# Matrix memory by quarters and sparse attention over all tiles, each as one program

## What was changed

`by_parts` goes. Matrix memory becomes one program over 16 tiles, cut into halves for the gates and quarters (four tiles) for the rest; the query-key products are copied from the accumulators to memory by ScalarE, and VectorE's instructions cover a quarter each. The sparse attention gets a function of its own over 16 tiles: the scores and largest values of the second half's tiles are taken within the steps of the first half, the thresholds still by halves, each threshold subtraction stands one step earlier in VectorE's order, and the add to x one step later.

```diff
-    "L2x": lambda c: by_parts(c, 2 * HT, matrix_lstm),
+    "L2x": matrix_lstm,
-    "L3x": lambda c: by_parts(c, 2 * HT, lambda c: attention(c, "L3x", "ctx", mode="sparse", ...)),
+    "L3x": sparse_attention,
...
+def sparse_attention(c):
...
+    STEPS = nt + lag + 5
+    def tile_at(k):
+        if k == half_tiles or not 0 <= k <= nt:
+            return None
+        return k if k < half_tiles else k - 1
+    def scored_at(k):
+        return half_tiles + k if 1 <= k < half_tiles else None
...
         def _(pe):
...
+            for k in range(STEPS):
+                if scored_at(k) is not None:
+                    scores(scored_at(k))
+                if tile_at(k - lag) is not None:
+                    turn_probs(tile_at(k - lag))
+                if tile_at(k - lag - 2) is not None:
+                    turn_output(tile_at(k - lag - 2))
+                if tile_at(k - lag - 1) is not None:
+                    weigh_values(tile_at(k - lag - 1))
+                if tile_at(k - lag - 2) is not None:
+                    project(tile_at(k - lag - 2))
+                if k == HT + 2:
+                    values(2)
+                if k == half_tiles + 1:
+                    count_open_rows(1)
+                if k == half_tiles + 2:
+                    values(3)
...
         def _(v):
...
+            for t in range(half_tiles):
+                largest(t)
+            sum_largest(0)
+            find_thresholds(0)
+            largest(half_tiles)
+            settle_thresholds(0)
+            less_threshold(0)
+            for k in range(STEPS):
+                if tile_at(k - lag - 3) is not None:
+                    add(tile_at(k - lag - 3))
+                if tile_at(k + 1) is not None and k != half_tiles:
+                    if k == half_tiles + 1:
+                        normalise(tile_at(k - lag - 1))
+                        settle_thresholds(1)
+                        less_threshold(tile_at(k))
+                    less_threshold(tile_at(k + 1))
+                if scored_at(k) is not None:
+                    largest(scored_at(k))
+                if tile_at(k - lag - 1) is not None and k != half_tiles + 1:
+                    normalise(tile_at(k - lag - 1))
+                if tile_at(k - lag - 4) is not None:
+                    scale(v, following, c.x, c.h, tile_at(k - lag - 4))
+                if k == half_tiles - 1:
+                    sum_largest(1)
+                if k == half_tiles:
+                    find_thresholds(1)
...
 def matrix_lstm(c):
...
+    qk = c.ring[:].rearrange("p s n -> p (s n)")[:, 0:4096].rearrange("p (h n) -> p h n", h=H4)
...
         def _(pe):
...
+            turn(0)
+            turn(1)
+            gate_logits(0)
+            query_keys(0)
+            turn(2)
+            turn(3)
+            decays(0)
+            levels(0)
+            query_keys(1)
+            levels(1)
+            gate_logits(1)
+            turn_C(0)
+            weigh(0)
+            turn_C(1)
+            decays(1)
+            weigh(1)
+            levels(2)
+            levels(3)
+            turn_C(2)
+            weigh(2)
+            turn_C(3)
+            weigh(3)
...
         def _(v):
...
+            magnitudes(0)
+            log_forget(0)
+            inputs(0)
+            spread_inputs(0)
+            spread_inputs(1)
+            shift(0)
+            shift(1)
+            combine(0)
+            magnitudes(1)
+            combine(1)
+            log_forget(1)
+            heads_of(0)
+            inputs(1)
+            spread_inputs(2)
+            spread_inputs(3)
+            heads_of(1)
+            add(0)
+            shift(2)
+            add(1)
+            shift(3)
+            combine(2)
+            norm(0)
+            combine(3)
+            norm(1)
+            heads_of(2)
+            heads_of(3)
+            add(2)
+            add(3)
+            norm(2)
+            norm(3)
```

More of the change, by code:

```diff
@@ L25 @@
 SLOTS = 3
-LT = 8
 ROOMS = 11
@@ L404, in scale @@
                         ALU.subtract, ALU.mult).then_inc(m.normed, 1)
[L407 to L425, removed]
 def quarter(q):
@@ L508, in attention @@
     kx = lambda t: c.room(t % 2)
[L509 to L515, removed]
+    buf = lambda t: c.room(3 + t % 3)
     probsT = lambda t: c.room(6 + t % 2)
@@ L533, in attention @@
     values_taken = lambda q: 2 * HT * q if latent else 2 * q
-    lag = 1 if mode in ("sparse", "bias") else 2
+    lag = 1 if mode == "bias" else 2
     with nc.Block() as block:
@@ L649, in _ @@
                 keys_and_queries(0)
[L650 to L661, removed]
             for k in range(nt + lag + 2):
                 ahead, step = k // HT + 1, k % HT
[L664 to L670, removed]
+                if k < nt:
+                    scores(k)
+                if k == 0 and not latent:
+                    values(0)
+                if ahead < quarters and step == 0:
+                    turn(ahead)
                 if 0 <= k - lag < nt:
@@ L678, in _ @@
                     project(k - lag - 2)
-                if ahead < quarters and not sparse:
+                if ahead < quarters:
                     if latent and step < 2:
@@ L750, in weights @@
             def weights(k):
[L751 to L756, removed]
+                act.wait_ge(s.shifted, k + 1)
+                act.activation(buf(k), buf(k), ACT.Exp, scale=exp_scale).then_inc(s.probs_ready, 1)
             take_turned(0)
@@ L767, in _ @@
                 take_queries(0)
[L768 to L777, removed]
             for k in range(nt + lag + 2):
                 ahead, step = k // HT + 1, k % HT
[L781 to L787, removed]
+                if k == 0 and not latent:
+                    take_values(0)
+                if ahead < quarters and step == 0:
+                    take_turned(ahead)
                 t = k - lag
@@ L805, in _ @@
                         act.copy(c.oT[:, tok(t)], oT_ps(t)).then_inc(s.oT_ready, 1)
-                if k < nt and not sparse:
+                if k < nt:
                     weights(k)
-                if ahead < quarters and not sparse:
+                if ahead < quarters:
                     if latent and step < 2:
@@ L848, in spread_keys @@
                     .then_inc(s.kx_ready, 1)
-            behind = nt if sparse else lag + 3
+            behind = lag + 3
             for k in range(nt + behind):
@@ L955, in _ @@
                 if k < nt:
[L956 to L959, removed]
+                    shift(k)
                 if 0 <= k - lag - 1 < nt:
@@ L981, in _ @@
                         norm_scale(c, v, r, c.h, c.hn, ahead + 1, "rms", c.w(n + "_n1"))
-def thresholds(c, v, s, sp, z):
-    by_row = lambda a: a.rearrange("p (r k) -> p r k", k=TOP)
[L988 to L1016, removed]
-    v.tensor_tensor(open_rows, top[:, :, TOP - 1], tau, ALU.is_gt).then_inc(sp.compared, 1)
-    v.wait_ge(sp.compared, 1)
-    v.tensor_reduce(c.row_open[:], open_rows, AX.X, ALU.max).then_inc(sp.row_open, 1)
-    v.wait_ge(sp.open_ps, 1)
-    v.tensor_copy(c.count_open[:], c.ps[0:1, 3, 0:1]).then_inc(sp.count_open, 1)
-    v.wait_ge(sp.count_open, 1)
-    open_count = v.value_load(c.count_open[0:1, 0:1], min_val=0, max_val=P)
-    with v.If(open_count > 0):
-        v.memset(c.room(1), 1.0).then_inc(sp.step, 1)
-        v.wait_ge(sp.step, 1)
-        v.memset(c.room(1).rearrange("p (h k) -> p h k", k=S)[:, :, 0], 0.0).then_inc(sp.step, 1)
-        for t in range(c.nt):
-            sort_rows(c, v, sp.step, t, z(t))
-    v.tensor_tensor(tau, tau, of_head, ALU.add).then_inc(sp.shifted_tau, 1)
-    v.wait_ge(sp.shifted_tau, 1)
@@ L1041, in sort_rows @@
+def sort_rows(c, v, step, t, of_row, z, row_starts):
+    spare = [c.hn[:, 8 * k:8 * k + 8].rearrange("p t d -> p (t d)") for k in range(2)]
     shaped = lambda a: a.rearrange("p (h k) -> p h k", k=S)
@@ new lines, in matrix_lstm @@
+    by_head = lambda i, tiles: T(i, tiles).rearrange("p t h -> p h t")
+    shaped = lambda a: a.rearrange("p (h t k) -> p h t k", h=H4, k=S)
+    flat = lambda a: a.rearrange("p h t k -> p h (t k)")
+    weights = lambda q: shaped(c.room(q % 2))
+    spread = lambda q: shaped(c.room(2 + q % 2))
+    C = lambda q: shaped(c.room(4 + q % 2))
+    CT = lambda q: c.room(6 + 3 * (q % 2))
+    qk = c.ring[:].rearrange("p s n -> p (s n)")[:, 0:4096].rearrange("p (h n) -> p h n", h=H4)
+    qk_of = lambda q: qk[:, :, q * HT * S:(q + 1) * HT * S]
@@ L1952, in _ @@
         def _(sp):
-            for b in range(2):
-                for u in range(2):
-                    sp.dma_start(values[part(u), :, b], c.context[0, part(b), c.own_tiles]).then_inc(s.values, 16)
+            for h in range(2):
+                for b in range(2):
+                    for u in range(2):
+                        sp.dma_start(values[h][part(u), u::2, b], c.context[0, part(b), of_half(h)][:, u::2])\
+                            .then_inc(values_in[h], 16)
         @block.tensor
@@ L1959, in _ @@
```

(206 more changed lines are left out.)

487 lines of the change are left out of this document (349 added, 138 removed).

## What the kernel has to compute

```python
# layer 2, cross: matrix memory, 4 heads of 32; q from x, k = v = context
log_D = where(causal, cs[i] - cs[j], -inf) + igate          # cs: running sum of log forget gates
D = exp(log_D - max(log_D));  C = (q @ k.T) / sqrt(32) * D
normalizer = maximum(abs(sum(C)), exp(-max(log_D)))
out = multihead_layernorm((C / (normalizer + 1e-6)) @ v)

# layer 3, cross: attention with 16 heads of 8, keys and values from the context
def sparsemax(x):                                           # in place of softmax
    x = x - max(x);  zs = sort_descending(x);  cssv = cumsum(zs) - 1
    k = sum(zs > cssv / rank)
    return clip(x - cssv[k - 1] / k, 0)
```

## Where the time went without the edit

| | |
|---|---|
| time, median of 3 runs | 1791.98 us (1784.16 to 1795.23) |
| the profiled execution's own time | 1798.92 us |
| its span | 1797.1 us |
| TensorE matmuls busy | 1206.6 us, 67% |
| VectorE busy | 1063.3 us, 59% |
| ScalarE busy | 626.0 us, 35% |
| GpSimd busy | 665.7 us, 37% |
| mean granted TensorE clock | 0.77 |

### Profiler output for the unedited kernel

One profiled execution on the slowest core, in us unless ns is written; L12 is line 12 of the kernel. 1 busy time (PEld: TensorE's weight loads), 2 busy tenths in 40 slices (PEclk: granted clock), 3 DMA queues, 4 the chain that ended last, 5 costly groups with the idle time before them and its releaser, 6 DMA issues. The chain is left out here.

```text
span 1797.1 us, 35666 instructions
## 1 busy us (share of the span) xinstructions
PE 1206.6 (67%) x14040; PEld 918.3 (51%) x14040; DVE 1063.3 (59%) x2911; ACT 626.0 (35%) x1479; POOL 665.7 (37%) x729
## 2 busy tenths in 40 slices
PE   7882438827888679374667444199839857666888
PEld 5652437726766646362345343088715616253556
DVE  4879611156999758615776657234379854444773
ACT  2541113306666646023553111022124334333443
POOL 3337444423555445532223114623343331413320
PEclk9885569969999889585877655599978765656788
DMA  9900046440000094040000010345310000000000
GB/s 256 132 2 2 29 118 179 143 130 2 3 2 3 3 136 58 17 120 3 1 1 16 9 24 7 102 139 179 120 35 2 1 1 2 1 1 1 1 2 24
DMA packets 74059, 90.19 MB, mean 50 GB/s; under 512 B 5823, under 2 KB 61186, under 8 KB 73248
## 3 DMA queue, kind: packets, MB, share of 16 engines
q1 hardware_dynamic: 67872, 77.94, 18.6%
q0 software_dynamic: 6016, 9.93, 1.6%
HBM read 57.60 MB, written 32.69 MB: 50 GB/s over the span
## 5 line engine op out<-in xcount | busy, mean ns | idle before, releaser
L846 POOL TENSOR_TENSOR arena<-arena,small 128x1024 f32<-128x1024 f32 x96 | 184.4, 1926 | 154.4 <-ACT arena L704 90.7
L394 POOL TENSOR_SCALAR var_eps<-moments 128x1 f32<-128x1 f32 (+1 forms) x136 | 33.6, 247 | 405.9 <-DVE moments L387 405.9
L606 PE MATMUL ps<-arena,q 64*64 64x512 f32 x768 | 129.9, 751 | 57.8 <-issue 20.6
L755 ACT ACTIVATE arena<-arena 128x1024 f32<-128x1024 f32 x92 | 97.3, 1058 | 179.1 <-DVE arena L920 127.9
L616 PEld LDWEIGHTS ps<-small,arena 128*128 128x128 f32 x736 | 101.8, 167 | 82.6 <-ACT arena L755 48.0
L616 PE MATMUL ps<-small,arena 128*128 128x128 f32 x736 | 124.0, 323 | 24.3 <-ACT arena L755 22.7
L628 PE MATMUL ps<-vx,arena 128*64 128x18 f32 x3072 | 126.6, 228 | 3.7 <-issue 3.0
L628 PEld LDWEIGHTS ps<-vx,arena 128*64 128x64 f32 x3072 | 116.5, 160 | 24.3 <-issue 20.4
L795 ACT COPY arena<-ps 128x512 f32<-128x512 f32 x192 | 104.6, 586 | 53.3 <-PE ps L616 52.3
L1857 POOL TENSOR_TENSOR arena<-arena 128x512 f32<-128x512 f32 x64 | 79.8, 1282 | 104.2 <-DVE arena L1875 104.2
L396 POOL TENSOR_TENSOR rstd<-var_eps,minus_half 128x1 f32<-128x1 f32 (+1 forms) x136 | 105.3, 774 | 11.3
(11 more groups left out here) (324 smaller groups left out, 2786.0 us busy)
## 6 DMA issues: line engine op xcount, KB each, us to landing
expert_ring<-L2f_in SPq DMA_DIRECT2D x23, 704.0 KB, 4.2
expert_ring<-L0f_in SPq DMA_DIRECT2D x23, 578.0 KB
slots_L0f<-blank SPq DMA_DIRECT2D x1, 8385.0 KB, 56.9
slots_L2f<-blank SPq DMA_DIRECT2D x1, 8385.0 KB, 56.8
small<-small_in SPq DMA_DIRECT2D x1, 4231.5 KB, 19.2
expert_ring<-L1f_in SPq DMA_DIRECT2D x8, 512.0 KB
arena<-slots_L0f SPq DMA_DIRECT2D x23, 129.0 KB, 3.1
arena<-slots_L2f SPq DMA_DIRECT2D x23, 129.0 KB, 3.6
```

Source lines behind the costliest of these rows:

```text
L606: last = pe.matmul(c.ps[part(b), m], c.q[part(m), at:at + S], kx(t)[part(m), b * 512:(b + 1) * 512], start=True, stop=True)
L755: act.activation(buf(k), buf(k), ACT.Relu if sparse else ACT.Exp, scale=exp_scale).then_inc(s.probs_ready, 1)
L846: g.tensor_tensor(kx(t).rearrange("p (b h k) -> p b h k", b=2, k=S), bcast(of_tile, 2, HEADS // 2), bcast(bcast(c.w("head_of_row"), 2, S), ...
```

## Expected

It took VectorE's work to bound the matrix memory and TensorE, busy 27.78 of 31.40 us at clock 0.57, the sparse steps. 1792 - 21 - 32 = 1739, with slack 1742 us, range 1722 to 1766.

## Timing with the edit

The kernel now needs 4.6% less time.

| | before | after |
|---|---|---|
| time, median | 1793.16 us (1784.16 to 1795.23, 4 runs) | 1707.83 us (1705.04 to 1716.41, 4 runs) |
| ratio to before | | 0.9539, 95% interval 0.9506 to 0.9573 |
| span of the profiled execution | 1797.1 us | 1703.9 us |
| mean granted TensorE clock | 0.77 | 0.792 |

What follows compares the result with a forecast made beforehand.

Steps and rivals of the forecast that it cites:

- Matrix memory, forecast 21 us: Matrix memory as one program: VectorE nearly dense after about 20 us, stage about 98 us, a gain of 21.
- the bare start, the other waits and the tail: Matrix memory: one bare start, the remaining waits and a short tail, added to VectorE's perhaps 67 us to give about 98.
- Sparse attention, forecast 32 us: Sparse attention's two programs made one: net from 194 to about 162 us, a gain of 32.
- early subtraction: Sparse attention steps: subtracting the threshold early shortens steps by up to 0.7 us.
- The price of a step with a score tile: Sparse attention: VectorE's eight largest and TensorE's scores move into the steps, costing about 1.5 us a step.
- 28 + 9 us of scores hidden: Sparse attention: seven second-half score tiles under seven steps remove some 28 us, plus the second program's 9 us start.
- 10 given back: Sparse attention: total cost of moving eight-largest and score work into the steps, about 1.5 us each, 10 in all.
- a drain paid once: Sparse attention: the drain, about 8 us, is paid once.
- the thresholds to be saved on top: Sparse attention: most of the second program's threshold time becomes two thin steps; no separate size given.
- The counter-case: TensorE stays at 0.57, full; score tiles add 2.8 us each, matrix memory's longer order returns its gain: about 1790 us.

## Review

### Why the forecast had the sign right and the size wrong

The main cause: the new kernel is 85 us faster because in two stages TensorE and VectorE no longer wait for each other, and because in the sparse steps TensorE's granted clock then rose from 0.50 to 1.00. The matrix memory fell from 118.8 to 84.1 us, and with it alone the kernel took 1757.8 us against 1790.5. The sparse attention fell from 195.0 to 144.1 us by two changes of nearly equal worth. Merging the two programs, with the old VectorE order kept, gave 24.5 us (195.0 to 170.5). The order of VectorE's work (subtract a step earlier, add a step later), with nothing merged, gave 27.4 us (195.0 to 167.6; the kernel took 1757.0 us against 1790.5). Both stages gained more than forecast, by 13.7 and 18.9 us; either excess alone would have stayed within the forecast's range of 1722 to 1766 us.

- **Matrix memory, forecast 21 us, measured 34.7.** The mechanism was right: one bare start (VectorE waiting for the first gate logits) in place of two, then a VectorE that is nearly dense. Its work was forecast as 67 us and measured 66.5. Mis-sized was the term for the waits: the forecast put the bare start, the other waits and the tail at 31 us together (98 less 67), and they measured 17.6, with 13.1 at the start. With the second half held back until the first had ended the stage took 101.4 us, so 17.3 us come from the overlap of the halves. The other 17.4 are 2.8 us less work of VectorE and 14.6 us less waiting, as one quarter covers the other's waits within a half.

- **Sparse attention, forecast 32 us, measured 50.9.** The step that failed: "early subtraction shortens steps by up to 0.7 us", at most 11 us over 16 tiles, where the order gave 27.4. A step without score tiles fell by 3.27 us, from 6.13 to 2.86. The 0.7 is about what TensorE was idle in a step of the old order (27.78 us busy in 31.40), so TensorE's busy time was taken as fixed. It was the work at granted clock 0.57, and the clock was itself a product of the waits. In the old order TensorE had a loop of project, add, subtract, Relu, copy and project around it, waited about a microsecond in each round, and was granted 0.50. With the new order alone it ran gapless at 0.50 for some steps (5.20 us each), then at 1.00 (2.86 us each). So 0.93 us of the 3.27 is the loop, and 2.34 the clock.

- **That the gaps hold the clock was tested and is shown.** With the old order and 16 matmuls a step, whose result nobody reads, in TensorE's gaps, the granted clock was 1.00 in place of 0.50, and the step's own matmuls took 2.8 us in place of 5.27. The Trainium skill, "TensorE: Matmul & The Clock Gate", Part 1, says that the gate's default state is throttled and that activity releases it; the trace agrees in direction, with 5.27 us of matmuls at 0.50 while TensorE waited in each step and 2.8 at 1.00 once it did not. What sets the moment of the rise is open: with the new order alone TensorE ran without a gap for about 19 us in one program before it was granted 1.00, and for under 4 in the other.

- **The price of a step with a score tile was right, on a base that was wrong.** Such a step of the first half also scores a tile of the second; the forecast gave back 1.5 us for each. In the new kernel it took 4.30 us against 2.86 without, 1.4 more, with VectorE busy 4.20 and TensorE 4.10; but both ran at clock 1.00, which the forecast did not expect.

- **The forecast's net of 32 us for the sparse attention does not follow from its own terms.** Its terms for merging were 28 + 9 us of scores hidden, 10 given back and 8 for a drain paid once, which is 35, with the thresholds to be saved on top; with early subtraction that is up to 46, and it said 32 without a reason. Merging alone measured 24.5. Between the two halves the new kernel still spends 20.0 us in which TensorE works 7.4, so the second thresholds were not hidden. By these terms merging was priced too high and the order much too low, two errors that partly cancel.

- **The counter-case, that TensorE stays near 0.57 and full and the gain is lost at about 1790 us, was in part a real state.** With the programs merged and the old order kept, a step of the second half took 6.13 us at 0.50. But the kernel took 1732.6 us: the matrix memory kept its gain, and merging gave its 24.5. A step with a score tile took 6.73 us at a mean clock of 0.75, only 0.6 more than one without. The 2.8 us that the counter-case put on a score tile also holds the keys, queries and values; a tile's score matmuls took 1.99 us at 0.50 and 1.09 at 1.00.

### What to carry to other kernels

When TensorE is nearly full at a granted clock near 0.5 and waits a little in each round, do not take its busy time for a floor; here 5.27 us of matmuls became 2.86. Find the loop that makes it wait, see whether an instruction of another engine can move a step ahead, and price the step at both clocks. When a stage is split into two programs, or takes every step for all tiles at once, count the waits of the engine with the most work: here 48.9 us of VectorE's waits became 17.6, because another quarter's work covered most of them and the longest, the first, was paid once.

### What was not expected of the hardware

The first thresholds of the new sparse program cost 4.4 us more than the second ones, in the same instructions. VectorE's timeline, first and second half:

```profile
1427.41 1.50 DVE L1172 COPY row_max<-L_qkv 128x128 f32<-128x128 f32 x1
1428.94 2.82 DVE L1174 TENSOR_TENSOR L_qkv<-L_qkv,row_max 128x1024 f32<-128x1024 f32 x1
1431.80 3.88 DVE L1178 TENSOR_TENSOR_SCAN L_qkv<-L_qkv 128x1024 f32<-128x1024 f32 x1
...
1478.90 0.28 DVE L1172 COPY row_max<-L_qkv 128x128 f32<-128x128 f32 x1
1479.21 1.22 DVE L1174 TENSOR_TENSOR L_qkv<-L_qkv,row_max 128x1024 f32<-128x1024 f32 x1
1480.47 2.29 DVE L1178 TENSOR_TENSOR_SCAN L_qkv<-L_qkv 128x1024 f32<-128x1024 f32 x1
```

GpSimd's timeline at the first of them:

```profile
1426.87 6.66 POOL L1139 TENSOR_TENSOR arena<-arena,small 128x1024 f32<-128x1024 f32 x3 [7.04 <-ACT arena L1053]
```

The copy, the subtraction and the scan are longer by 1.22, 1.60 and 1.59 us while GpSimd spreads keys from 1426.87 to 1433.53, and the next VectorE instruction, from 1435.71, has its usual length again. The Trainium skill, "SBUF — State Buffer", section "Who interferes with whom", says that VectorE and GpSimd share a pair of ports under an exclusive lock. The trace agrees with that in time, and in the kernel before, where GpSimd ran nothing beside them, the three took 0.27, 1.23 and 2.29 us. No run took GpSimd's work away from the new kernel, so the cause isn't shown.

The attention after the sparse stage, whose code did not change, took 124.3 us in the new kernel and 118.2 before. VectorE worked 84.28 us there against 81.51. It did so again with the matrix memory half by half (124.3), and not with the old order (116.5), with the matrix memory alone (118.2) or with the new order alone (118.1). Why is open.
